# Expert tiles of a quantised FFN and MoE block: transposes by DMA in place of TensorE

## The edit

- Token rows go to `xT` by a DMA transpose on the SP queue, from SBUF for the shared tiles and from the buffer in device memory for the routed ones; `xT` has two buffers. The rows' three words of metadata come by a small DMA of their own.
- ScalarE and VectorE split the activations into f16 halves before they are turned (`hs`, one buffer); one DMA transpose of 128 x 1920 f16 turns them into `h_T`, which now has two buffers in the SP queue's order.
- The transposes and PSUM drains of TensorE, ScalarE and VectorE for both are gone, and gate products alternate between two PSUM buffers.
- Late experts are issued in pairs, and the routed loops take ten tiles a round, with ten tiles behind the loops.

```diff
-        xin = sb("xin", [P, RING, ROW])
...
         y_scale = sb("y_scale", [P, KT])
-        dst = sb("dst", [P, KT + 1], I32)
-        xT = sb("xT", [P, 2, DC, P], F16)
+        dst = sb("dst", [P, KT], I32)
+        xT = sb("xT", [P, 2, 2 * DC, P], F16)
         work = sb("work", [P, 2 * I])
         silu = work[:, 0:I].rearrange("p (b n) -> p b n", b=2)
...
-        h_T = sb("h_T", [P, 2, IC, P], F16)
+        hs = sb("hs", [P, HS + REST + REST % 2], F16)
+        h_T = sb("h_T", [P, 2, 2 * IC - 1, P], F16)
         yb = sb("yb", [P, RING, D])
         idx = sb("idx", [P, RING], U32)
 
...
             def load_late(e):
 
-                if e > FIRST_LATE:
-                    sp.wait_ge(ld_late, 16 * (e - FIRST_LATE))
-                sp.dma_start(W[:, raw(e):raw(e) + EW], experts[e]).then_inc(ld_late, 16)
...
+                if e >= FIRST_LATE + 2:
+                    sp.wait_ge(ld_late[e % 2], 16 * ((e - FIRST_LATE) // 2))
+                sp.dma_start(W[:, raw(e):raw(e) + EW], experts[e]).then_inc(ld_late[e % 2], 16)
+
+            def turn_x(k):
+
+                if k >= 2:
+                    sp.wait_ge(u_done, k - 1)
+                if k < T:
+                    sp.wait_ge(rows_ready, k + 1)
+                    src = rows[:, k, 0:D].bitcast(F16)
+                else:
+                    j = k - T
+                    if j >= RING:
+                        sp.wait_ge(meta_ready, k - RING + 1)
+                    sp.dma_start(meta[:, j % RING, :], moved[j * P:(j + 1) * P, D:ROW]).then_inc(meta_in[j % RING], 16)
+                    src = moved[j * P:(j + 1) * P, 0:D].bitcast(F16)
+                sp.dma_start_transpose(xT[:, k % 2], src).then_inc(xT_in[k % 2], 16)
+
+            def turn_h(k):
+
+                sp.wait_ge(hs_low, k + 1)
+                if k >= 2:
+                    sp.wait_ge(d_done, k - 1)
+                sp.dma_start_transpose(h_T[:, k % 2], hs[:, 0:HS]).then_inc(hT_in[k % 2], 16)
+
+            turn_x(0)
+            for k in range(KT):
+                if k + 1 == T:
+                    sp.wait_ge(sent, 16 * TOPK * T)
+                    sp.wait_ge(blank_out, 16)
+                if k + 1 < KT:
+                    turn_x(k + 1)
+                if k == 7:
+                    sp.wait_ge(hid_ready, BATCH * DC)
+                    load_late(2)
+                    load_late(3)
+                if k == T:
+                    sp.wait_ge(xT_in[(T - 1) % 2], 16 * (T // 2))
+                    sp.wait_ge(owner_ready, 1)
+                    load_late(4)
                     load_late(5)
-                if j == 2 * RING - 1:
+                if k == T + 2:
                     sp.wait_ge(d_done, T)
                     load_late(6)
-                if j == 3 * RING - 2:
                     load_late(7)
-            with sp.Fori(3, JT // RING) as g:
-                for u in range(RING):
-                    sp.wait_ge(xT_ready, g * RING + (u + 1 + T - RING))
-                    sp.wait_ge(meta_ready, g * RING + (u + 1 + T - RING))
-                    load_x(g * RING + u, u)
-            sp.wait_ge(xT_ready, KT - RING + 1)
-            sp.wait_ge(meta_ready, KT - RING + 1)
-            load_x(JT, 0)
-            sp.wait_ge(xin_ready[0], 16 * (JT // RING + 1))
+                if k >= 1:
+                    turn_h(k - 1)
+            turn_h(KT - 1)
             sp.wait_ge(added, 16 * (KT + 2))
 
...
 
-            gate_ps = ps[:, 0:2 * BANK].rearrange("p (b n) -> p b n", b=2)[:, :, 0:HALF]
-
-            def silu_of(k, first=False):
+            def gate_ps(par):
+
+                return ps[:, 4 * par * BANK:(4 * par + 2) * BANK].rearrange("p (b n) -> p b n", b=2)[:, :, 0:HALF]
+
+            def silu_of(k, par, first=False):
                 act.wait_ge(g_done, k + 1)
                 act.wait_ge(meta_ready, k + 1)
                 if not first:
                     act.wait_ge(h_ready, k)
-                A(silu, gate_ps, ACT.Silu, scale=gup_inv[:, bass.ds(k, 1)]).then_inc(silu_ready, 1)
+                A(silu, gate_ps(par), ACT.Silu, scale=gup_inv[:, bass.ds(k, 1)]).then_inc(silu_ready, 1)
 
             def sum_h(k):
 
                 act.wait_ge(h_ready, k + 1)
                 A(work[:, 0:I], h, ACT.Abs, accum_out=h_inv[:, 0:1]).then_inc(h_summed, 1)
+
+            def high_h(k, turned=None):
+
+                act.wait_ge(h_step, k * 2 + 2)
+                if turned:
+                    act.wait_ge(*turned)
+                at = IC * P
+                A(hs[:, at:at + I], h, ACT.Copy, scale=h_inv[:, 2:3]).then_inc(hs_high, 1)
+                A(hs[:, I:I + 2 * REST].rearrange("p (q n) -> p q n", q=2),
+                  h[:, I - REST:I].unsqueeze(1).to_broadcast([P, 2, REST]), ACT.Copy, scale=h_inv[:, 2:3])\
+                    .then_inc(hs_high, 1)
 
             def drain_y(i, u):
                 act.wait_ge(d_done, i + 1)
                 act.wait_ge(yscale_ready, i + 1)
                 A(yb[:, u, :], bank(6, 0, D), ACT.Copy, scale=y_scale[:, bass.ds(i, 1)]).then_inc(y_ready, 1)
 
-            def drain_x(k):
-                act.wait_ge(xT_raw, k + 1)
-                A(xT[:].rearrange("p s c t -> p (s c t)"), bank(7, 0, D).bitcast(F16), ACT.Copy).then_inc(xT_ready, 1)
-
-            def high_h(k):
-                act.wait_ge(t_done, k + 1)
-                A(h_T[:, 0].rearrange("p c t -> p (c t)"), ps[:, 4 * BANK:6 * BANK], ACT.Copy).then_inc(hT_high, 1)
...
+                if k == 0:
+                    act.wait_ge(consts, CONSTS)
+                high_h(k, (hT_in[(k - 1) % 2], 16 * ((k - 1) // 2 + 1)) if k else None)
                 if k >= 2:
                     if k >= 2 + RING:
                         act.wait_ge(added, (k + 1 - RING) * 16 + 16)
                     drain_y(k - 2, (k - 2) % RING)
                 if k in TURN:
...
+            def routed(q, u):
+                k = tile_at(q, u)
+                silu_of(k, u % 2)
+                sum_h(k)
+                high_h(k, (hT_in[(u - 1) % 2], (pair_at(q, u - 1) + 1) * 16))
+                act.wait_ge(added, (tile_at(q, u) + (2 - RING)) * 16)
+                drain_y(tile_at(q, u - 2), (T + u - 2) % RING)
...
                 if not first:
-                    dve.wait_ge(hn_ready, k)
+                    dve.wait_ge(hs_high, k * 2)
+                    dve.wait_ge(hs_low, k)
                 V.tensor_tensor(h.rearrange("p (b n) -> p b n", b=2), silu, up_ps, ALU.mult).then_inc(h_ready, 1)
...
 
             def low_h(k):
-                dve.wait_ge(hT_high, k + 1)
-                n = (IC - 1) * P
-                V.tensor_tensor(h_T[:, 1, 0:IC - 1].rearrange("p c t -> p (c t)"), ps[:, 4 * BANK:4 * BANK + n],
-                                h_T[:, 0, 0:IC - 1].rearrange("p c t -> p (c t)"), ALU.subtract)
-
-                V.scalar_tensor_tensor(h_T[:, 1, IC - 1], h_T[:, 0, IC - 1], sel_h[:, 0:1],
-                                       ps[:, 4 * BANK + n:6 * BANK], ALU.mult, ALU.add).then_inc(hT_low, 1)
+                dve.wait_ge(hs_high, k * 2 + 2)
+                V.scalar_tensor_tensor(hs[:, 0:I], h, h_inv[:, 2:3], hs[:, IC * P:IC * P + I], ALU.mult, ALU.subtract)\
+                    .then_inc(hs_low, 1)
 
             def scales_of(k):
                 return dve.value_load(tile_slot[0:1, bass.ds(k, 1)], min_val=0, max_val=E - 1) + 1
...
-                if k >= 1:
-                    low_h(k - 1)
+                low_h(k)
...
+            def product(which, par, at):
+
+                base = 2 if which else 4 * par
                 for c in range(DC):
                     a = 2 * PAIR * (2 * c + which)
                     for part, low in ((0, 0), (0, 1), (1, 0)):
                         for b in range(2):
-                            ins = M(bank(2 * which + b, 0, HALF), xT[:, part, c, :],
+                            ins = M(bank(base + b, 0, HALF), xT[:, par, part * DC + c, :],
                                     Wh[:, bass.ds(at + (a + low * I + b * HALF), HALF)],
                                     start=(c == 0 and part == 0 and low == 0), stop=(c == DC - 1 and part == 1))
                 return ins
 
-            def gate(k, at, first=False):
-                pe.wait_ge(xT_ready, k + 1)
+            def gate(k, par, turned, at, first=False):
+                pe.wait_ge(*turned)
                 if not first:
-                    pe.wait_ge(silu_ready, k)
-                product(0, at).then_inc(g_done, 1)
-
-            def up(k, at, first=False):
+                    pe.wait_ge(silu_ready, k - 1)
+                product(0, par, at).then_inc(g_done, 1)
+
+            def up(k, par, at, first=False):
                 if not first:
                     pe.wait_ge(h_ready, k)
-                product(1, at).then_inc(u_done, 1)
-
-            def down(i, at, first=False):
-                pe.wait_ge(hT_low, i + 1)
+                product(1, par, at).then_inc(u_done, 1)
+
+            def down(i, par, turned, at, first=False):
+                pe.wait_ge(*turned)
```

(237 more changed lines are left out.)

40 lines of the change are left out of this document (7 added, 33 removed).

## What the kernel has to compute

```python
def _swiglu(x, gate_up, down):
    h = jnp.einsum('bsd,fd->bsf', x, gate_up)
    g, u = jnp.split(h, 2, axis=-1)
    return jnp.einsum('bsi,di->bsd', jax.nn.silu(g) * u, down)      # I = 938, D = 256
...
out = _swiglu(x, shared_gate_up, shared_down)
probs = jax.nn.softmax(logits.astype(jnp.float32), axis=-1)
top_p, sel = jax.lax.top_k(probs, TOPK)                             # TOPK = 2 of E = 8
top_p = top_p / (jnp.sum(top_p, axis=-1, keepdims=True) + 1e-08)
cw = jnp.sum(top_p[..., None] * jax.nn.one_hot(sel, E, dtype=top_p.dtype), axis=2)
for e in range(E):
    y = _swiglu(x, experts_gate_up[e], experts_down[e])
    out = out + cw[..., e:e + 1] * y
...
x = x + _L1_ffn_ref(...)
```

## Where the time went without the edit

| | us |
|---|---|
| time, median of 3 runs (lowest to highest) | 737.85 (736.46 to 740.03) |
| span of the profiled execution | 733.9 |
| TensorE matmuls busy (share of the span) | 619.3 (84%) |
| VectorE busy | 541.6 (74%) |
| ScalarE busy | 403.9 (55%) |
| GpSimd busy | 261.5 (36%) |
| DMA, mean over the span | 78 GB/s |
| share of PE in the chain of work that ended last | 51% |

### One profiled run, no edit

One profiled execution on the slowest core, in us unless ns is written; L12 is line 12 of the kernel. 1 busy time (PEld: TensorE's weight loads), 2 busy tenths in 40 slices (PEclk: granted clock), 3 DMA queues, 4 the chain that ended last, 5 costly groups with the idle time before them and its releaser, 6 DMA issues.

```text
span 733.9 us, 12863 instructions
## 1 busy us (share of the span) xinstructions
PE 619.3 (84%) x3787; PEld 389.4 (53%) x3791; DVE 541.6 (74%) x1050; ACT 403.9 (55%) x593; POOL 261.5 (36%) x270
## 2 busy tenths in 40 slices
PE   5594577992599869878839999999999999999993
PEld 2242123440546546545526666666666666666663
DVE  2899578848889896988827888878798878743331
ACT  2596674441156335455516666666666666666662
POOL 2052895095225740147751312222222222222112
PEclk9898699996599968999969999999999999999999
DMA  8960001310000145112357445222121221212111
GB/s 298 363 234 22 1 0 62 144 43 29 1 0 2 14 142 205 15 52 82 81 195 266 111 120 190 37 29 35 29 36 29 30 35 29 36 29 36 15 14 22
DMA packets 26556, 57.09 MB, mean 78 GB/s; under 512 B 3072, under 2 KB 22784, under 8 KB 25120
## 3 DMA queue, kind: packets, MB, share of 16 engines
q1 hardware_dynamic: 16864, 45.01, 17.3%
q0 software_dynamic: 9664, 11.74, 10.5%
HBM read 37.45 MB, written 19.29 MB: 77 GB/s over the span
## 4 chain that ended last, share of the span: by engine, by line
PE 51%; DVE 22%; POOL 14%; issue 9%; ACT 3%; DMA 1%; POOLq 0%; DVEq 0%; ACTq 0%
PE ps L1290 27%; PE ps L1313 14%; PE ps L1324 5%; POOL weight_slots L495 5%; POOL moved_rows L556 3%; DVE small L807 3%; PE ps L1264 2%; DVE weight_slots L915 2%; DVE work L1068 2%; DVE weight_slots L904 1%; DVE h_T L1091 1%; PE ps L1281 1%; DVE weight_slots L923 1%; POOL weight_slots L512 1%; DVE weight_slots L926 1%
## 5 line engine op out<-in xcount | busy, mean ns | idle before, releaser
L1290 PE MATMUL ps<-weight_slots,xT 128*128 (+1 forms) x1344 | 280.5, 364 | 4.7 <-ACT xT L661 2.4
L528 POOL DMA_INDIRECT out_rows<-yb,idx x56 | 95.0, 1696 | 304.3 <-ACT yb L657 235.1
L1290 PEld LDWEIGHTS ps<-weight_slots,xT 128*128 128x128 f16 x1344 | 131.0, 98 | 134.7 <-issue 3.9
L1313 PE MATMUL ps<-weight_slots,h_T 128*128 (+1 forms) x1176 | 141.9, 277 | 17.0 <-DVE h_T L1094 17.0
L1313 PEld LDWEIGHTS ps<-weight_slots,h_T 128*128 128x128 f16 x1176 | 113.3, 99 | 33.7 <-DVE h_T L1094 12.9
L1068 DVE TENSOR_TENSOR work<-work,ps 128x938 f32<-128x938 f32 x56 | 63.0, 1125 | 61.2 <-PE ps L1290 58.4
L652 ACT ACTIVATE work<-work 128x938 f32<-128x938 f32 x56 | 55.2, 986 | 61.1 <-DVE work L1068 61.1
L1091 DVE TENSOR_TENSOR h_T<-ps,h_T 128x896 f16<-128x896 f32 x56 | 60.8, 1085 | 26.6 <-ACT h_T L665 25.5
L661 ACT ACTIVATE xT<-ps 128x512 f16<-128x512 f16 x57 | 34.0, 597 | 83.3 <-PE ps L1281 83.0
L854 DVE SCALAR_TENSOR_TENSOR weight_slots<-weight_slots,wscale (+2 forms) x63 | 65.2, 1037 | 16.8 <-POOL weight_slots L505 10.1
L665 ACT ACTIVATE h_T<-ps 128x1024 f16<-128x1024 f32 x56 | 57.2, 1022 | 18.9 <-PE ps L1324 18.3
(11 more groups left out here) (197 smaller groups left out, 759.8 us busy)
## 6 DMA issues: line engine op xcount, KB each, us to landing
weight_slots<-in_experts SPq DMA_DIRECT2D x9, 2900.0 KB, 10.2
moved_rows<-weight_slots SPq DMA_DIRECT2D x1, 5330.0 KB, 28.9
xin<-moved_rows SPq DMA_DIRECT2D x41, 130.0 KB, 2.1
weight_slots<-in_x_t SPq DMA_DIRECT2D x4, 512.0 KB, 7.9
out_rows<-work SPq DMA_DIRECT2D x16, 128.0 KB, 1.8
weight_slots<-in_w_in_t SPq DMA_DIRECT2D x1, 1024.0 KB, 10.8
weight_slots<-in_w_out SPq DMA_DIRECT2D x1, 1024.0 KB, 10.5
out_rows<-yb,idx POOLq DMA_INDIRECT x56, 3.9
```

What stands on the lines that cost most here:

```text
L528: G.indirect_dma_start(out, bass.IndirectOffsetOnAxis(ap=idx[:, u:u + 1], axis=0), yb[:, u, :], None, compute_op=ALU.add).then_inc(added, 16)
L1290: ins = M(bank(2 * which + b, 0, HALF), xT[:, part, c, :], Wh[:, bass.ds(at + (a + low * I + b * HALF), HALF)], start=(c == 0 and part == ...
L1313: M(bank(6, 0, D), h_T[:, part, c, :], Wh[:, bass.ds(at + (a + low * DU), D)], start=(c == 0 and part == 0 and low == 0), stop=False)
```

## Timing with the edit

New time over old: 1.0469, so slower.

The changed kernel takes 772.94 us (769.9 to 776.67, 4 runs) beside 737.69 us before: ratio 1.0469, interval 1.0425 to 1.0512. It is slower by about 35 us. Its profiled execution spans 774.3 us, 40.4 more than the one of before.

The account below looks back on a forecast made before the run. The prediction took TensorE to bound the routed stage before the change, and the loop through one buffer after it. It summed 738 + 16 (loop) + 22 (pairs of loads) to about 776 us, range 700 to 930.

Parts of the forecast that it names:

- TensorE's saving: Routed stage: row and activation transposes leave TensorE, 1.09 us a tile, 44 us over 40 tiles if nothing else limits.
- The loop through one buffer: Routed stage: scaling, low half, DMA transpose, then next tile; 4.5 to 10.6 us, likeliest 8.7, so +16 us.
- The pairs of loads: Two pairs in first routed tiles, one in shared: late expert loads ahead of transposes stall TensorE, together about +22 us.
- The shared stage: Shared tiles: waits mostly for VectorE and the scatter of rows, so little was counted there.
- The other side: Routed stage: transposes at expert load's rate, TensorE limits at 7.2 us a tile, about 716 us; chance of faster 0.37.

## Review

### Why the total was right and its terms were not

The kernel went from 737.69 to 772.94 us; the forecast was 776. The direction was right, and so were the two mechanisms it named, loads that stall the transposes and a loop through one buffer. The sizes of the terms were not: the loop was put 22 us too high, the pairs 12 too low, and 9 us in the shared stage were missing, so that the total came out 3 us from the median is luck. The main cause of the loss is the SP queue: three pairs of expert loads stand ahead of the transposes, and the stretches that hold them take 34 us more than before (12.6 and 21.6). With the same bytes sent in quarters, spread over tiles and behind the transposes, the kernel took 744.07 us, about 29 less. The gain that could have paid for it, 44 us of transposes taken from TensorE, came to 6 us.

- **TensorE's saving.** The forecast took 1.09 us off each routed tile of 8.31 if nothing else became the limit. That is what it is worth: with two buffers for the split activations and no more weights to split, the tile took 7.21 us. In the changed kernel it took 8.13 (469.53 to 745.93 us over 34 tiles).
- **The loop through one buffer** (scale, form the low half, transpose, and only then the next tile), forecast at 8.7 us a tile and so a loss of 16 us in all, was mis-sized. It took 8.13 and gave 6 us. The forecast had no row of a DMA transpose and stretched between two plain transfers; its 8.7 left 5.9 us for the transpose (8.7 less 1.07, 1.1 and 0.6). In the steady tiles of the changed kernel 5.3 us passed on the mean from the issue of the transpose to the next scaling, and 2.7 from there to the next issue, as forecast. That the loop was the limit is shown twice: a second buffer brought the tile to 7.54 us and the time to 757.02, and turning eight blocks of fifteen instead brought the landing to 3.1 us, the tile to 7.46 and the time to 742.0.
- **The pairs of loads**, forecast at +22 us, took 34. The step set some 20 us of queue against one to two tiles of work that TensorE has ahead, 5 to 12 us a pair; the pauses were 12.88, 7.88 and 12.20. At the two routed pairs TensorE worked on for 10.2 and 7.5 us after the held-up transpose was issued (410.85 to 421.08, 437.50 to 445.03), about one tile, and ScalarE, which waits for the same transpose, went on 16.2 and 17.8 us after it (427.01, 455.30). The single buffer adds about 2 us a pair: TensorE's down product needs a result drained that ScalarE drains only after scaling into the buffer that has just come free (TensorE on at 428.96 and 457.23). It is not the main part, since with a second buffer the pause behind the last pair was still 11.20 us. After a pause TensorE also runs slowly: 24 matmuls took 7.18 us instead of 4.97 at shared tile 8, and the granted clock was 0.50 from 457 to 462 us.
- **The shared stage** was counted as little because it waits mostly for VectorE. It lost 9 us before tile 7, in the main for that very reason. Before, VectorE formed the low half of the previous tile, whose inputs were ready; after, it forms that of the same tile and waits about 1.28 us for ScalarE's scaling, six times, 7.7 us. With that step moved behind the tile's recurrence work the kernel took about 9 us less by the ratios (some 4 to 13 by their intervals), and 6.2 of the 9.1 us before tile 7 were back. An unchanged amount of work on the limiting engine was read as no change, but its order had become a chain.
- **The other side**, about 716 us with TensorE the limit at 7.2 us a tile, held 22 us of stalls; without them it would be 694. With the loads spread and two buffers the kernel took 726.24 us, ratio 0.983 (0.979 to 0.987) to the kernel before: the change can gain, but 32 us less than that. Of these 9 lie in the shared stage before tile 7 (86.1 us from tile 0 instead of 77.0) and 12 in 25 tiles beside the weight splits, 7.71 us on the mean (440.88 to 633.67) instead of 7.21. With VectorE busy 88% there and ScalarE's scaling waiting 67.6 us in all for VectorE's scale `h_inv`, VectorE's order is the likely limit, but no run isolated that.

The tail (+2.5 us) and the wait for the scattered rows (+1.3) were not looked into further.

### What to carry to other kernels

A transpose moved from an engine to a DMA queue is off the busy engine but gets a place in a queue: look at what is issued ahead of it, and cut long loads into pieces that go behind it. Count how many buffers lie between the producer and the transpose, since with one the whole time to landing is part of every round, and compare that round, not the busy time, with the engine that is relieved. When a step moves from the previous item to the current one, read from the timeline of its engine whether its inputs are ready at its new place.

### What the runs showed of the hardware

- A DMA transpose of fifteen 128 x 128 f16 blocks (480 KB) from SBUF to SBUF landed 4.9 us after its issue (median of the 28 of 56 whose landing the trace gives; 5.0 over all 56 in the run with the loads in quarters), one of eight blocks 3.1 us. From the two sizes that is about 0.26 us a block, 127 GB/s, and some 1.0 us beside. The expert loads that stood alone in the run with the quarters landed in 10.0 us for 2,900 KB, 297 GB/s. With the DMA engines 0.77 busy, mostly with transposes, they moved 111 GB/s; in the changed kernel from 415 to 420 us, with a pair of loads on its way, they were busy all the time and moved 423 GB/s. The Trainium skill, page "Advanced Engine Details and Errata", section "X-Bar Transpose (TRN2)", says that transposing DMAs on TRN2 are as fast as regular ones; the measurement here differs, the transposes ran at less than half that rate.
- Packets under 512 B rose from 3,072 to 147,952; the trace has 136,192 packets of 256 B that the kernel before had not, 2,432 a tile over 56 tiles, the 608 KB of a tile's two transposes.
- A transpose issued behind two expert loads landed up to 17.7 us after its issue, and SP itself stood at its issue for 15.69 us, so nothing else on that queue went out either. The Trainium skill, page "DMA: Bandwidth & Descriptors", section "Queues, rings and completion order", says that each DMA engine takes descriptors in the order of its ring; the trace agrees, with 17.7 us beside a median of 4.9.
